# A macaron layer on eight cores: a reordered second mixer loop, residual loads on another queue, and a last tile stored in row chunks

**Profile.** The page is one execution under the profiler, slowest core; times in us unless marked ns, Lnnn a source line. Parts: engine busy times, 40 slices in busy tenths (PEclk is TensorE's granted clock), DMA queues, the critical chain, the costliest instruction groups (busy, mean ns, idle before and its releaser), DMA issues.

```text
span 1803.8 us, 25322 instructions; the slowest of 8 cores (1782.6 to 1803.8 us)
## 1 busy us (share of the span) xinstructions
PE 1494.9 (83%) x7459; PEld 654.8 (36%) x7459; DVE 964.8 (53%) x1310; ACT 817.9 (45%) x1206; POOL 345.1 (19%) x457
## 2 busy tenths in 40 slices
PE   1568899999897378798989898989784888999993
PEld 0123343444343134344434443434331333444441
DVE  5875868675798615257236634743832453333453
ACT  1134443354454146477318634851702555454541
POOL 0000011112233034614612541153000000000000
PEclk9588999999998689899999999999986999999997
DMA  5754356646755334233353245236147111300133
GB/s 156 242 148 117 94 142 146 151 105 137 197 209 207 99 107 128 62 87 92 101 180 94 82 131 179 83 85 181 60 140 262 70 48 47 117 1 1 60 128 116
DMA packets 95737, 216.14 MB, mean 120 GB/s; under 512 B 12740, under 2 KB 22376, under 8 KB 93640
## 3 DMA queue, kind: packets, MB, share of 16 engines
q1 hardware_dynamic: 80600, 162.62, 30.0%
q0 software_dynamic: 13408, 50.11, 9.9%
q10 hardware_dynamic: 1600, 1.80, 0.4%
HBM read 183.66 MB, written 53.87 MB: 132 GB/s over the span
## 4 chain that ended last, share of the span: by engine, by line
PE 65%; DVE 10%; DMA 8%; issue 8%; ACT 4%; POOL 3%; SPq 1%; ACTq 1%; DVEq 1%; POOLq 0%
PE ps L432 32%; PE ps L509 12%; PE ps L660 3%; PE ps L520 3%; PE ps L388 2%; PE ps L630 2%; DMA out<-xr 2%; PE ps L344 1%; ACT ybuf L1234 1%; DMA wo<-woutb 1%; DMA wi<-winb 1%; PE ps L581 1%; PE ps L582 1%; PE ps L350 1%; DMA ybuf<-lbr 1%
## 5 line engine op out<-in xcount | busy, mean ns | idle before, releaser
L432 PE MATMUL ps<-hb,wbuf 128*128 128x512 bf16 x1536 | 366.2, 398 | 54.7 <-DVE hb L765 35.9
L432 PE MATMUL ps<-ybuf,wbuf 128*128 128x512 bf16 x1536 | 352.2, 386 | 17.3 <-DVE wbuf L828 8.0
L509 PE MATMUL ps<-hb,wi 128*128 128x512 bf16 x1120 | 278.2, 401 | 33.8 <-DMA wi<-winb 23.1
L432 PEld LDWEIGHTS ps<-hb,wbuf 128*128 128x128 bf16 x1536 | 152.0, 101 | 263.0 <-issue 106.4
L432 PEld LDWEIGHTS ps<-ybuf,wbuf 128*128 128x128 bf16 x1536 | 151.0, 99 | 210.1 <-issue 39.4
L1217 ACT ACTIVATE ybuf<-ps,bc_sb 128x512 bf16<-128x512 f32 x192 | 128.8, 685 | 184.3 <-PE ps L432 184.3
L878 DVE SCALAR_TENSOR_TENSOR hb<-ps,bc_sb,hb 128x512 bf16<-128x512 f32 x192 | 141.0, 748 | 117.2 <-PE ps L432 116.8
L509 PEld LDWEIGHTS ps<-hb,wi 128*128 128x128 bf16 x1120 | 112.6, 102 | 180.7 <-issue 67.9
L1234 ACT ACTIVATE ybuf<-ybuf,lnb_sb,lnw_sb 128x512 bf16<-128x512 bf16 x192 | 138.4, 804 | 0.3
L863 DVE TENSOR_TENSOR sqb<-ybuf 128x2048 bf16<-128x2048 bf16 x48 | 60.5, 1280 | 138.3 <-ACT ybuf L1217 138.3
L660 PE MATMUL ps<-yb,wo 128*128 128x512 bf16 x512 | 117.1, 390 | 14.7 <-DMA wo<-woutb 14.6
(11 more groups left out here) (166 smaller groups left out, 2000.4 us busy)
## 6 DMA issues: line engine op xcount, KB each, us to landing
wi<-winb SPq DMA_DIRECT2D x140, 256.0 KB, 2.8
qi<-wqt SPq DMA_DIRECT2D x48, 512.0 KB, 7.7
xh<-xin SPq DMA_DIRECT2D x16, 1024.0 KB, 10.2
out<-xh POOLq DMA_DIRECT2D x16, 1024.0 KB, 5.6
wo<-woutb SPq DMA_DIRECT2D x64, 256.0 KB, 4.8
xh<-out SPq DMA_DIRECT2D x16, 1024.0 KB, 8.8
wdq<-wbuf POOLq DMA_DIRECT2D x48, 256.0 KB, 6.5
wbuf<-wdq SPq DMA_DIRECT2D x48, 256.0 KB, 6.8
```

The source lines that it names most:

```text
L432: mm = e.matmul(out=bank(G % 3), lhsT=wtile(w, dc)[:, och * 128:och * 128 + 128], rhs=hchunk(dc, t) if which == 1 else ychunk(n, dc), star ...
L509: mm = e.matmul(out=ubank(u), lhsT=wslot(u)[:, dc * 128:(dc + 1) * 128], rhs=hchunk(dc, t), start=dc == 0, stop=dc == 7)
```

**Old kernel.**

| quantity | us |
|---|---|
| time, median of 3 runs (lowest to highest) | 1806.45 (1804.52 to 1943.41) |
| the profiled execution, its own time | 1805.37 |
| its span, slowest core (all cores) | 1803.8 (1782.6 to 1803.8) |
| PE busy in the span | 1494.9 (83%) |
| DVE busy | 964.8 (53%) |
| ACT busy | 817.9 (45%) |
| POOL busy | 345.1 (19%) |
| residual add after a matmul (line 878), mean of one | 0.748 |
| granted TensorE clock, mean of the slowest core | 0.924 |

**Task.**

```python
# x: (8, 2048, 1024) f32; ln() has no weights, eps 1e-5; b = one sequence per core
x = x + 0.5 * ffn(ln(x))      # three blocks of two 1024x1024 linears (4-bit weights, scales, LoRA):
x = x + mixer(ln(x))          #   y = gelu(layernorm(lin(h))); h = lin(y) + h
x = x + 0.5 * ffn(ln(x))      # the same weights a second time

def mixer(u):                 # state space mixer, inner width 2048, 32 heads of 64, state 128
    z, xBC, dt = split(u @ W_in)
    xBC = silu(causal_conv4(xBC)); dt = softplus(dt + dt_bias)
    y = ssd(x * dt, -exp(A_log) * dt, B, C)      # chunked scan with a state carried along the sequence
    y = y * silu(z)                              # gate
    return layernorm(y) @ W_out                  # 2048 -> 1024
```

**Change tried.** The second loop takes its units from one list, `loop2_units`: for t = 0 to 2 the eight output chunks of tile t stand between the gates and states of tile t+1 instead of behind them; for t = 3 they stay in a row. All engines, and the weight loads of SyncE (`sp_wi`, `sp_wo`), follow that list. ScalarE works out the normalizer `grr` ahead of the gates (`act_gr`). The residual loads `xr` move from SyncE to GpSimd's queue, each issued behind the store of the chunk two before (`pool_xr`). In the second feed-forward, the hook of tile 2 (the half-weighted residual sum) stands ahead of the last linear, and tile 3 is summed and stored chunk by chunk of 128 rows as its results come, from SyncE. In both feed-forwards the first half of the last normalization is issued one chunk earlier.

```diff
@@ -197,6 +197,24 @@
+    def loop2_units(t):
+        n = t + 1
+        if t < 0:
+            seq = ["st0", 6, 7, 8, 9, "st1", 10, 11, 12, 13, "st2", 14, 15, "st3"]
+        else:
+            seq = ["st0", 3, 4, "o0", 5, "st1", 6, "o1", 7, 8, "st2", "o2", 9, 10, "o3", "st3",
+                   11, 12, "o4", 13, "o5", 14, "o6", 15, "o7"]
+        units = []
+        for v in seq:
+            if isinstance(v, int):
+                units.append(("z", n, v))
+            elif v[0] == "s":
+                units.append(("st", n, int(v[2])))
+            else:
+                units.append(("o", t, int(v[1])))
+        return units
     def mixer_order():
...
@@ -715,16 +730,16 @@
             if n < 4:
-                z = 3 if t >= 0 else 6
-                for q in range(4):
-                    pe_state(e, n, q)
-                    for _ in range(4 if q == 3 else 3):
-                        if z < 16:
-                            pe_proj(e, ("z", n, z))
-                            z += 1
+                for kind, tt, i in loop2_units(t):
+                    if kind == "z":
+                        pe_proj(e, ("z", n, i))
+                    elif kind == "st":
+                        pe_state(e, n, i)
+                    else:
+                        pe_out(e, t, i)
                 if n < 3:
                     pe_tok(e, n + 1)
-            if t >= 0:
+            else:
                 for och in range(8):
...
@@ -890,6 +905,16 @@
             dve_cast(e, 4 + t)
+    def dve_hook_chunk(e, och):
+        j = 30 + och // 4
+        x = xhalf(j)[:, (och % 4) * 512:(och % 4) * 512 + 512]
+        if och % 4 == 0:
+            e.wait_ge(s["xl%d" % (j % 3)], 16 * (j // 3 + 1))
+        e.wait_ge(s["res"], 23 * 8 + och + 1)
+        e.scalar_tensor_tensor(out=x, in0=hchunk(och, 3), scalar=0.5, in1=x,
+                               op0=OP.mult, op1=OP.add).then_inc(s["xlast"], 1)
...
@@ -984,19 +1009,24 @@
                 dve_ln_mid(e, n - 5)
-            if call == 0 and n == 11:
-                dve_hook(e, 0, 2)
+            if n == 11:
+                dve_hook(e, call, 2)
             for och in range(8):
                 dve_res(e, call, n, och)
+                if call == 1 and n == 11 and och:
+                    dve_hook_chunk(e, och - 1)
                 if call == 0 and n in (1, 3, 5) and och in (1, 2, 3, 6, 7):
...
                     (dve_ln_scale if och < 2 else dve_ln_shift)(e, n - 5, och % 2)
+                if och == 3 and n == 10:
+                    dve_norm(e, N + 1, 0)
                 if och == 4:
+                    if n < 10:
+                        dve_norm(e, N + 1, 0)
                     if n < 11:
-                        dve_norm(e, N + 1, 0)
                         dve_norm(e, N + 1, 1)
...
@@ -1010,8 +1040,7 @@
         else:
-            dve_hook(e, 1, 2)
-            dve_hook(e, 1, 3)
+            dve_hook_chunk(e, 7)
...
@@ -1178,14 +1207,17 @@
                 dve_gvar(e, t)
-            for q in range(4):
-                if n < 4:
-                    dve_sadd(e, n, q)
+            if n < 4:
+                for kind, tt, i in loop2_units(t):
+                    if kind == "st":
+                        dve_sadd(e, n, i)
+                    elif kind == "o":
+                        dve_out(e, t, i)
+            else:
+                for och in range(8):
+                    dve_out(e, t, och)
             if n < 3:
                 dve_tok(e, n + 1)
-            if t >= 0:
-                for och in range(8):
-                    dve_out(e, t, och)
...
@@ -1465,17 +1497,13 @@
                 act_gm2(e, t)
+                act_gr(e, t)
             if n < 4:
-                z = 3 if t >= 0 else 6
-                for q in range(4):
-                    for _ in range(4 if q == 3 else 3):
-                        if z < 16:
-                            act_zsil(e, n, z)
-                            z += 1
-                    if q < 3:
-                        act_sbc(e, n, q + 1)
-            if t >= 0:
-                act_gr(e, t)
+                for kind, tt, i in loop2_units(t):
+                    if kind == "z":
+                        act_zsil(e, n, i)
+                    elif kind == "st" and i < 3:
+                        act_sbc(e, n, i + 1)
             if n < 3:
...
@@ -1498,7 +1526,7 @@
                     e.dma_start(out=cdgb[k - 30], in_=cdg[k - 30]).then_inc(s["winc"], 16)
-        for i in range(8):
+        for i in range((8, 6)[call]):
             if call == 0:
...
@@ -1507,7 +1535,7 @@
                         ).then_inc(s["xst%d" % (j % 3)], 16)
-        last = (15, 31)[call]
+        last = (15, 29)[call]
         for j in range(last - 2, last + 1):
...
@@ -1617,7 +1645,22 @@
+    def pool_xr(e, o):
+        t, och = o // 8, o % 8
+        if o >= 3:
+            e.wait_ge(s["ost%d" % (o % 3)], 16 * (o // 3))
+        e.dma_start(out=xr[:, (o % 3) * 512:(o % 3) * 512 + 512],
+                    in_=out_t[och * 128:(och + 1) * 128, t * 512:(t + 1) * 512]
+                    ).then_inc(s["xo%d" % (o % 3)], 16)
     def pool_out(e, t, och):
+        pool_store(e, t, och)
+        o = t * 8 + och
+        if 1 <= o < 30:
+            pool_xr(e, o + 2)
+    def pool_store(e, t, och):
         o = t * 8 + och
...
@@ -1653,13 +1698,13 @@
             if n < 4:
-                pool_xdec(e, n, 0)
                 for q in range(4):
+                    pool_xdec(e, n, q)
                     pool_sgm(e, n, q)
-                    if q < 3:
-                        pool_xdec(e, n, q + 1)
+                    if t >= 0 and q:
+                        pool_out(e, t, q - 1)
             if t >= 0:
-                for och in range(8):
+                for och in range(3 if n < 4 else 0, 8):
                     pool_out(e, t, och)
...
@@ -1749,6 +1794,32 @@
                 sp_x(e, 1, 24 + i)
+            for och in range(8):
+                e.wait_ge(s["xlast"], och + 1)
+                x = xhalf(30 + och // 4)[:, (och % 4) * 512:(och % 4) * 512 + 512]
+                e.dma_start(out=out_t[och * 128:(och + 1) * 128, 3 * 512:4 * 512],
+                            in_=x).then_inc(s["xlst"], 16)
+            e.wait_ge(s["xlst"], 128)
+    def sp_wi(e, u):
+        k = WPOS[u]
+        if k >= NWI:
+            e.wait_ge(s["projmm"], k - NWI + 1)
+        e.dma_start(out=wi[:, (k % NWI) * 1024:(k % NWI + 1) * 1024],
+                    in_=winb[wrow(u)]).then_inc(s["wi%d" % (k % NWI)], 16)
+        if u[0] == "in":
+            U = u[1] * 18 + u[2]
+            if U >= 3:
+                e.wait_ge(s["cvmm"], U - 2)
+            e.dma_start(out=dslot(U), in_=cdgb[u[2]]).then_inc(s["cdl%d" % (U % 3)], 16)
+    def sp_wo(e, u):
+        o = u[1] * 8 + u[2]
+        for i in (2 * o, 2 * o + 1):
+            if i >= NWO:
+                e.wait_ge(s["omm"], i - NWO + 1)
+            e.dma_start(out=wohalf(i), in_=woutb[u[2]][:, (i % 2) * 1024:(i % 2 + 1) * 1024]
+                        ).then_inc(s["wo%d" % (i % NWO)], 16)
...
@@ -1756,37 +1827,12 @@
             e.dma_start(out=dst, in_=src).then_inc(s["mconst"], 16)
-        k = 0
-        for t in range(-1, 4):
-            n = t + 1
-            while k < len(WORDER) and (WORDER[k][1] <= n or WORDER[k][0] == "dt" and
-                                       WORDER[k][1] <= n + 1):
-                if k >= NWI:
-                    e.wait_ge(s["projmm"], k - NWI + 1)
-                e.dma_start(out=wi[:, (k % NWI) * 1024:(k % NWI + 1) * 1024],
-                            in_=winb[wrow(WORDER[k])]).then_inc(s["wi%d" % (k % NWI)], 16)
-                if WORDER[k][0] == "in":
-                    U = WORDER[k][1] * 18 + WORDER[k][2]
-                    if U >= 3:
-                        e.wait_ge(s["cvmm"], U - 2)
-                    e.dma_start(out=dslot(U), in_=cdgb[WORDER[k][2]]
-                                ).then_inc(s["cdl%d" % (U % 3)], 16)
-                k += 1
-            if t < 0:
-                continue
-            for och in range(8):
-                o = t * 8 + och
-                for i in (2 * o, 2 * o + 1):
-                    if i >= NWO:
-                        e.wait_ge(s["omm"], i - NWO + 1)
-                    e.dma_start(out=wohalf(i), in_=woutb[och][:, (i % 2) * 1024:(i % 2 + 1) * 1024]
-                                ).then_inc(s["wo%d" % (i % NWO)], 16)
-                if o >= 3:
-                    e.wait_ge(s["ost%d" % (o % 3)], 16 * (o // 3))
-                e.dma_start(out=xr[:, (o % 3) * 512:(o % 3) * 512 + 512],
-                            in_=out_t[och * 128:(och + 1) * 128, t * 512:(t + 1) * 512]
-                            ).then_inc(s["xo%d" % (o % 3)], 16)
+        for u in MIXORDER:
+            if u[0] in ("dt", "in", "z"):
+                sp_wi(e, u)
+            elif u[0] == "o":
+                sp_wo(e, u)
     def stage_end(e, k):
```

(15 more changed lines are left out.)

**Forecast.** TensorE was taken to bound the kernel except in waits of the second mixer loop and at the end. Gains of 18.5 + 2 + 18 + 4 = 42.5 us, rounded up to 43.5, gave 1763 us, between 1748 and 1782.

**Outcome.** The edit saved 2.5% of the run time.

The changed kernel took 1761.32 us (median of 4 runs, 1757.17 to 1762.22). Its ratio to the kernel before is 0.9753, with a 95% interval of 0.9728 to 0.9778: about 45 us of 1806 are gone. The ratios leave out slow runs, such as the 1943.41 us in the table of before; where such runs are recorded core by core, some of the cores had a lower granted clock. The profiled execution took 1757.17 us, its slowest core spanned 1755.6 us (all cores 1743.0 to 1755.6), at a mean granted clock of 0.929.

A forecast was written before the change was run, and what follows sets the result against it.

The forecast's parts named there:

- the second mixer loop: Second mixer loop: interleaving hides 6 of 8.6 us of TensorE's idle time, three times, 18 us.
- the end: Behind the last matmul: of 26.1 us without TensorE work about 7.5 us remain, so 18.5 us go.
- rounding: Sum raised from 42.5 to 43.5 us, since the head of the next first loop may find its weights loaded.
- The earlier normalization: Ahead of the last linear: normalization issued earlier shortens the wait by perhaps 2 us.
- The last tile: Mixer's last tile, idle 10.1 us: without weight loads behind residual loads, some 4 us come back.
- The strongest way to the other side: Mixer: GpSimd, waiting for stores, delays states and convolutions some 15 us per tile, three times: about 1812 us; no chance given.

**Why the total came out as forecast, and three of its terms did not.**

The kernel became 2.5% faster, 1761.3 us measured against 1763 forecast, and it did so for the two reasons named: the second mixer loop and the end. That the sum came out is luck: 15.3 us of gains that it had too small or not at all (9.2 in the stretch of the three interleaved loops, 4.7 ahead of it, 1.4 ahead of the last linear) stood against 12.9 us that it had too large or had not seen (6.2 lost in the first feed-forward, 4.7 behind the last tile, 1.0 at the end and 1.0 of rounding).

**The main cause: TensorE no longer waits in the second loop.** Interleaving the eight output chunks with the gates and states took the stretch that holds the three interleaved loops and the first loops behind them from 452.4 to 425.2 us (medians over cores). The second loops alone went from 210.3 to 181.3 us, 9.7 us each, and TensorE's idle time in them from 20.1 us to nothing. In a window of 66 us over one such loop TensorE is busy for 66.0 us. With only the mixer's part of the change the stretch was 426.4 us and the kernel's ratio to the one before 0.980; with only the residual loads moved to the other queue it was 454.4 us and the ratio 0.998, because the second loops gained 11.3 us and the first loops behind them lost 12.7; with the interleaving but the loads on their old queue, 424.9 us. So it is the order of the work, and not the queue. (The order is that of all engines and of the weight loads; no run separates these.) From one state to the next there are now 8.6 us or more of gates and chunks on TensorE, where three gates gave 5.2 us against 3.59 us of GpSimd's xdec and the state scaling behind that. Each chunk has other work beside the circle of store, load and add, which took 13.3 us for three chunks where they stood in a row.

**The step that was mis-sized.** The forecast counted 8.6 us of idle TensorE in one second loop and took 6 of them, 18 us for three. The second loops gave 29.0 us. All of their idle time went, 20.1 us, and some 8 us more (29.0 less 20.1, less 0.8 us of small matmuls that now stand behind the loop), which the forecast put at nothing: matmuls behind a wait had run at a lowered clock. In the loop that was counted, 25 matmuls took 6.84 us at a mean granted clock of 0.75 behind a wait of 3.29 us, and 5.13 us at 1.00 ahead of it; without the waits the loops run at 1.00. The first loops behind them, from which the forecast's rounding hoped for a gain, became 2.4 us longer, 0.8 of it these small matmuls, and the whole stretch gave 27.2 us. The forecast also left out the first, shorter second loop (t = -1), where four gates in place of three now stand between states: the stretch from the mixer's first projection to the first statistics matmul fell from 221.7 to 217.0 us, in the kernel with the mixer's part alone to 217.7. Which of that stretch's waits went was not isolated by a run.

**The end: right in size, not in its parts.** Forecast was 7.5 us behind the last matmul and 18.5 us gained: one residual add, one sum and a store of 5.62 us, with the last load already done. Measured was 26.3 to 6.2 us with the end's part of the change alone, and 8.8 us in the whole change, 17.5 us gained. In the whole change, on the slowest core, 7.5 us pass from the end of the last matmul to the end, but they are 1.1 us until the last load lands, 3.8 us of VectorE's sums behind it (1749.34 to 1753.15), 2.1 us for the last store, and issues. The store was priced too high and the load and the sums too low. The 5.62 us were those of a 256 KB store amid other traffic. At the quiet end of the mixer a store of this size on GpSimd's queue took 2.29 us. The Trainium skill, in "DMA: Bandwidth & Descriptors", section "Anatomy of one DMA — SWDGE (gpsimd) path", gives 2.0 us plus the bytes over 436 thousand for a DMA of this queue, an estimate of 2.6 us for 256 KB; the 2.29 us is near that, and the transfers amid traffic, 3.84 to 5.97 us in the changed kernel's last tile, lie above it.

**The earlier normalization: wrong in both places.** The forecast gave it 2 us ahead of the last linear of the second feed-forward. There it does save 3.4 us (296.6 to 293.2 us from the last layer norm to the last matmul), but with it the end no longer hangs on those matmuls. It hangs on the chain that begins with the hook of tile 2: a store of 4.93 us, a load of 7.34 us into the freed slot, and the last sums, together 21.6 us from the hook on. The median of the cores is 22.6 us from hook to end with both normalizations early, and also 22.6 with both in their old place, though the last matmul ends 14.1 us behind the hook in the one and 17.5 in the other. That hook waits for the matmuls of tile 2, which the normalization of tile 3 does not move. So the stretch behind the last matmul grew by 2.6 us (6.2 with both normalizations in their old place, 8.8 with both early), and at most 0.7 us of the 3.4 were left.

The step that failed altogether was to follow the edit only into the second feed-forward. The same line serves the first, where W_out is multiplied with the norm weights (the fold) and ScalarE has casts of W_out ahead of the reciprocal root that the normalization needs. One cast waited 10.91 us for its load; VectorE, at the normalization one place early, stood idle for 7.64 us ahead of its part of the W_out fold, and TensorE waited 13.15 us for that. The fold went from 107.9 to 114.1 us, a loss of 6.2 us. With the first feed-forward's normalization alone put back it took 107.7 us, and the ratio to the kernel before was 0.970 in place of 0.975 (the intervals of the two ratios overlap; it is the stretch that shows it). The earlier issue as a whole thus cost 5.5 us or a little more.

**The last tile: right, and given back.** Its chunks went from 31.6 to 27.6 us, the 4 us that were forecast. Of the 10.1 us of idle time that the forecast counted there, 7.3 lay behind the tile's last matmul, 3.85 of them the final store; ahead of it the tile idled for 3.0 us (median), which went, and the rest is the same matmuls at a higher clock (0.96 to 0.98). The way from there to the last layer norm of the second feed-forward grew from 130.4 to 135.1 us. With the queue moved alone the two were 27.6 and 134.6, with the queue left and everything else changed 30.8 and 132.4. So the move of the residual loads gains 3.2 to 4.0 us in the last tile and loses 2.7 to 4.2 behind it. Of the 4.7 us lost in the whole change, two terms make up 3.9: the last chunk's sum ends 3.9 us behind its matmul in place of 1.8 (median), since the sums wait on the circle of store and load, and GpSimd's drain takes 6.11 in place of 4.31 us. The rest, 0.8 us, is within what chance moves.

**The strongest way to the other side did not happen.** The forecast's rival was that GpSimd, waiting for stores, holds states and convolutions up by some 15 us in each of three tiles and brings the time to about 1812 us (1763 + 45 is 1808). It did not hold the states up: no piece of GpSimd stands on the chain of waits between the chunks of an interleaved loop, and TensorE idles for 0.0 us there. The first loops, with the convolutions, grew by 2.4 us in all three.

By stretches: -27.2 (three loops), -4.7 (up to the first statistics), -17.5 (end), -3.4 (last linear), -4.0 (last tile), +4.7 (behind it), +6.2 (fold) add to -45.9 us; the ratio times 1806 us gives -44.6.

**What to carry to other kernels.**

Two groups of work that each wait on their own circle, one of compute engines and one of loads and stores, hide one another when they are interleaved; moving one of the transfers to another queue only renames the wait while the work still comes in a row with few buffers.

An instruction issued earlier on an engine that runs its program in order is a wait placed ahead of everything behind it: before moving it up, look at every place where the line runs, at what its operand waits for there, and at what stands behind it.

A gain ahead of the end counts only if the end hangs on it: follow the chain from the last instruction back, past the last matmul, before booking it.

A wait of TensorE can cost more than its length: where the granted clock is lower behind it, the matmuls that follow are slower too, and a table of idle time alone does not show that.

**What the runs showed of the hardware.**

GpSimd's drain at the end of the mixer took 4.31 us on all eight cores with the 32 stores of the mixer's output on its queue, and 6.11 us on all eight once the 32 residual loads were issued there as well, with the old order of the loop or the new. What it does in that time no record shows.

Behind a wait of 3.29 us in the second loop of before, TensorE's granted clock fell from 1.00 to 0.50 (2.4 to 1.2 GHz; 0.50 between 883.5 and 886.5 us), and 25 matmuls took 6.84 in place of 5.13 us.
